# Expert layer of the first block: all slots listed ahead, rows gathered ahead, results stored by slot and collected by token

### What is the reference?

```python
logits = xf @ gate_inp.T                      # 1024 tokens, 16 experts
topv, topi = jax.lax.top_k(logits, 4)
w = jax.nn.softmax(topv, axis=-1)
dense_w = jnp.zeros((n, E)).at[jnp.arange(n)[:, None], topi].set(w)
u = jnp.einsum('nc,ehc->neh', xf, W_up)       # C = 256, H = 448
g = jnp.einsum('nc,ehc->neh', xf, W_gate)
h = jax.nn.silu(g) * u
y = jnp.einsum('neh,ech,ne->nc', h, W_down, dense_w)
```

### What was edited?

All 32 picks of a partition (4 picks of 8 token tiles) get their slot number at once; the slot is split into block and lane, and 32 products of two 0/1 tables list all 47 blocks before the first one is computed. The per-block listing goes. All 47 gathers are issued in a row into a region that holds every block's rows; this region is shared with tensors of earlier stages and with the two tables. The result of a block is copied out of PSUM by VectorE, unscaled, and stored densely by slot in DRAM with an ordinary DMA. After the last store GpSimd gathers, for every tile and pick, 128 rows by the slot numbers (32 gathers), and VectorE adds each, times its share, to `x`. The scatters, `total` and its reload go. The down product has two PSUM banks in place of one.

```diff
@@ gpsimd
-                def gather(b):
-                    pool.wait_ge(id_set, b + 1)
...
-                def scatter(b):
-                    pool.wait_ge(scaled, b + 1)
-                    if b >= 1:
-                        pool.wait_ge(scattered, 16 * b)
-                    pool.indirect_dma_start(out=tables.total[:, :],
...
+                pool.wait_ge(tables.rows_out, 16)
+                pool.wait_ge(ids_set, 1)
+                for b in range(BLOCKS0):
+                    if b >= GATHERS:
+                        pool.wait_ge(xg_in[b % GATHERS], 16 * (b // GATHERS))
+                    pool.indirect_dma_start(out=xg[:, b, :], out_offset=None, in_=tables.rows[:, :],
                                             in_offset=bass.IndirectOffsetOnAxis(ap=ids[:, b:b + 1], axis=0))\
+                        .then_inc(xg_in[b % GATHERS], 16)
+
+                for j in range(4):
+                    pool.wait_ge(y_out[j], 16 * len(range(j, BLOCKS0, 4)))
+                pool.wait_ge(slots_set, 1)
+                pool.wait_ge(turned, BLOCKS0)
+                for t in range(TILES):
+                    for c in range(TOP0):
+                        n = TOP0 * t + c
+                        if n >= GATHERS:
+                            pool.wait_ge(yg_in[n % GATHERS], 16 * (n // GATHERS))
+                        pool.indirect_dma_start(out=yg[:, n, :], out_offset=None, in_=by_slot[:, :],
+                                                in_offset=bass.IndirectOffsetOnAxis(
+                                                    ap=slots[:, TILES * c + t:TILES * c + t + 1], axis=0))\
+                            .then_inc(yg_in[n % GATHERS], 16)
@@ tensor
-                def listing(b):
-                    pe.wait_ge(hit, b + 1)
...
+                pe.wait_ge(tabled, 1)
+                for n in range(PICKS):
+                    if n % (PICKS // 2) == 0:
+                        pe.wait_ge(lanes_hit, n // (PICKS // 2) + 1)
+                    last = pe.matmul(k.ps[:, 4, 0:BLOCKS0], lane_hit[:, n, :], table[:, n, :], start=n == 0,
+                                     stop=n == PICKS - 1)
+                last.then_inc(listed, 1)
...
@@ scalar
+                def store(b):
+                    act.wait_ge(y_ready, b + 1)
+                    act.dma_start(by_slot[b * SLOTS:(b + 1) * SLOTS, :], y[:, b % 4, :]).then_inc(y_out[b % 4], 16)
...
@@ vector
+                dve.memset(k.ps[:, 5, :], 0.0).then_inc(tail_zeroed, 1)
+                dve.memset(chosen_pad[:], 0.0)
+                dve.memset(tally[0][:], 0.0)
+                dve.memset(tally[1][:], 0.0)
...
+                link(shift_add(tally[0], chosen_pad, 1))
+                link(shift_add(tally[1], tally[0], 2))
+                link(shift_add(tally[0], tally[1], 4))
+                link(shift_add(tally[1], tally[0], 8))
+                for c in range(TOP0):
+                    last = dve.scalar_tensor_tensor(out=nth[:, c, :, :], in0=tally[1][:, :, 8:SPAN], scalar=float(c + 1),
+                                                    in1=chosen, op0=ALU.is_equal, op1=ALU.mult)
...
+                link(dve.tensor_tensor(picked[:], nth[:], of_picks(slot), ALU.mult))
+                link(dve.tensor_reduce(slot_f[:].rearrange("p (c t) -> p c t", c=TOP0), picked[:], AX.X, ALU.add))
+                dve.tensor_copy(slots[:], slot_f[:]).then_inc(slots_set, 1)
...
+                link(dve.tensor_tensor(block_hit, wide(block_f[:], BLOCKS0),
+                                       tables.index[:, 0:BLOCKS0].rearrange("p (o b) -> p o b", o=1)
+                                       .broadcast_to([P, PICKS, BLOCKS0]), ALU.is_equal))
+                dve.tensor_tensor(table, block_hit,
+                                  wide(tables.names[:].rearrange("p c t -> p (c t)"), BLOCKS0), ALU.mult).then_inc(tabled, 1)
+                for half in range(2):
+                    some = slice(half * (PICKS // 2), (half + 1) * (PICKS // 2))
+                    dve.tensor_tensor(lane_hit[:, some, :], wide(lane_f[:, some], SLOTS),
+                                      tables.lanes[:].rearrange("p (o s) -> p o s", o=1)
+                                      .broadcast_to([P, PICKS // 2, SLOTS]), ALU.is_equal).then_inc(lanes_hit, 1)
...
+                dve.wait_ge(listed, 1)
+                dve.sem_inc(experts_set, 1)
+                dve.tensor_copy(ids[:], k.ps[:, 4, 0:BLOCKS0]).then_inc(ids_set, 1)
...
+                def out_y(b):
+                    dve.wait_ge(down_done, b + 1)
+                    if b >= 4:
+                        dve.wait_ge(y_out[b % 4], 16 * (b // 4))
+                    dve.tensor_copy(y[:, b % 4, :], k.ps[:, 4 + 3 * (b % 2), 0:C]).then_inc(y_ready, 1)
...
+                for t in range(TILES):
+                    for c in range(TOP0):
+                        n = TOP0 * t + c
+                        dve.wait_ge(yg_in[n % GATHERS], 16 * (n // GATHERS + 1))
+                        link(dve.scalar_tensor_tensor(out=k.x[:, t, :], in0=yg[:, n, :],
+                                                      scalar=shares[:, TILES * c + t:TILES * c + t + 1],
+                                                      in1=k.x[:, t, :], op0=ALU.mult, op1=ALU.add))
```

More of the change, by code:

```diff
@@ L212, in _, with norm_tensors @@
                 norm.split_low(dve)
-def norm_tensors(nc, k, scope):
+def norm_tensors(nc, k, scope, region=None):
     k.norms += 1
-    k.xn = scope.enter_context(nc.sbuf_tensor(f"xn_{k.norms}", [P, TILES, C], F32))
+    if region is not None:
+        k.xn = region[:, XN_AT:XN_AT + TILES * C].rearrange("p (t c) -> p t c", t=TILES)
+    else:
+        k.xn = scope.enter_context(nc.sbuf_tensor(f"xn_{k.norms}", [P, TILES, C], F32))
     k.xt = [scope.enter_context(nc.sbuf_tensor(f"xt{s}_{k.norms}", [P, KC, TOKENS], F32R)) for s in range(2)]
@@ L662 @@
 BLOCKS0_PAD = 48
-CHUNK0 = 8
-ROW = C + E0
 H0T = H0 // P
 H0R = H0 - H0T * P
-WCOLS0 = 2 * KC * H0 + (H0T + 1) * C
-SHIFT = 8192.0
-W0RING, XGRING = 4, 4
+IN0 = 2 * KC * H0
+WCOLS0 = IN0 + (H0T + 1) * C
+W0RING = 4
 W0DMAS = 6
+GATHERS = 8
+PICKS = TOP0 * TILES
+ROUNDER = 12582912.0
+REGION = BLOCKS0 * C
+XN_AT = 3 * TOKENS
+SCRATCH_AT = XN_AT + TILES * C
 class Experts0Tables:
@@ L695, in __init__ @@
         self.weights_in = [sem(f"weights_in{j}") for j in range(W0RING)]
-        self.rows = nc.dram_tensor("e0_rows", (TOKENS + SLOTS, ROW), F32, kind="Internal").ap()
-        self.total = nc.dram_tensor("e0_total", (TOKENS + SLOTS, C), F32, kind="Internal").ap()
+        self.rows = nc.dram_tensor("e0_rows", (TOKENS, C), F32, kind="Internal").ap()
         self.gate_in, self.gate_split, self.routed = sem("gate_in"), sem("gate_split"), sem("routed")
-        self.const_set, self.rows_out, self.total_out = sem("const_set"), sem("rows_out"), sem("total_out")
+        self.const_set, self.rows_out = sem("const_set"), sem("rows_out")
     def fetch_first(self, sp):
@@ L714, in fetch @@
             sp.dma_start(to[:, :, H0T * P:H0], whole[:, :, rest:rest + H0R]).then_inc(weights_in, 16)
-        down, at = self.sources[2][pair], 2 * KC * H0
-        sp.dma_start(self.w[:, ring, at:at + H0T * C], down[:, H0T * C * j:H0T * C * (j + 1)]).then_inc(weights_in, 16)
-        sp.dma_start(self.w[0:H0R, ring, at + H0T * C:], down[H0R * j:H0R * (j + 1), 2 * H0T * C:]).then_inc(weights_in, 16)
+        down = self.sources[2][pair]
+        sp.dma_start(self.w[:, ring, IN0:IN0 + H0T * C], down[:, H0T * C * j:H0T * C * (j + 1)]).then_inc(weights_in, 16)
+        sp.dma_start(self.w[0:H0R, ring, IN0 + H0T * C:], down[H0R * j:H0R * (j + 1), 2 * H0T * C:])\
+          .then_inc(weights_in, 16)
     def prepare(self, pool):
@@ L742, in prepare, with experts0 @@
                            pattern=[[1, E0], [-1, E0]], channel_multiplier=0).then_inc(const_set, 1)
-        pool.iota(self.tokens[:, :, 0], [[P, TILES]], base=-TOKENS, channel_multiplier=1,
-                  allow_small_or_imprecise_dtypes=True).then_inc(const_set, 1)
+        pool.memset(self.steps[:, 0:1], -1.0).then_inc(const_set, 1)
     def write_rows(self, sp, norm):
[L747 to L751, removed]
         sp.wait_ge(norm.normed, TILES)
[L753 to L758, removed]
+        sp.dma_start(self.rows.rearrange("(t p) c -> p t c", p=P), self.k.xn[:]).then_inc(self.rows_out, 16)
+        sp.wait_ge(self.rows_out, 16)
+def experts0(nc, k, io, tables, region):
     sem = lambda what: stage_semaphore(nc, k, f"e0_{what}")
@@ L764, in experts0 @@
         PADDED = E0 + 8 - TOP0
+        SPAN = E0 + 8
         logits = tmp("logits", [P, TILES, PADDED], F32)
@@ L770, in experts0 @@
         wsum = tmp("wsum", [P, TILES], F32)
-        chosen = tmp("chosen", [P, TILES, E0], BF16)
+        chosen_pad = tmp("chosen", [P, TILES, SPAN], BF16)
+        chosen = chosen_pad[:, :, 8:SPAN]
+        tally = [tmp(f"tally{j}", [P, TILES, SPAN], F32) for j in range(2)]
+        nth = tmp("nth", [P, TOP0, TILES, E0], F32)
```

(213 more changed lines are left out.)

50 lines of the change are left out of this document (8 added, 42 removed).

### What does the profiler show before the change?

One profiled execution on the slowest core, in us unless ns is written; L12 is line 12 of the kernel. 1 busy time (PEld: TensorE's weight loads), 2 busy tenths in 40 slices (PEclk: granted clock), 3 DMA queues, 4 the chain that ended last, 5 costly groups with the idle time before them and its releaser, 6 DMA issues. The chain is left out here.

```text
span 1170.3 us, 19404 instructions
## 1 busy us (share of the span) xinstructions
PE 929.5 (79%) x6474; PEld 646.5 (55%) x6487; DVE 696.6 (60%) x1595; ACT 449.4 (38%) x1270; POOL 334.6 (29%) x489
## 2 busy tenths in 40 slices
PE   8897534999999999366878989979968512599997
PEld 4696412656656655245656766767847401355554
DVE  3477776434444342162385585584583398788887
ACT  2342221333333333115876556556420022254453
POOL 0100002444434444244324104114000171244442
PEclk9999656999999999768566669678656755799999
DMA  4000630565554422200102102102001110143341
GB/s 136 5 1 1 189 127 22 142 154 136 129 133 98 94 47 40 65 26 1 38 1 45 31 1 47 30 1 54 22 9 30 33 67 0 68 130 125 123 133 49
DMA packets 85254, 75.58 MB, mean 65 GB/s; under 512 B 49302, under 2 KB 74134, under 8 KB 84918
## 3 DMA queue, kind: packets, MB, share of 16 engines
q1 hardware_dynamic: 76150, 61.82, 18.0%
q0 software_dynamic: 9024, 12.71, 6.3%
HBM read 59.56 MB, written 14.95 MB: 64 GB/s over the span
## 5 line engine op out<-in xcount | busy, mean ns | idle before, releaser
L896 PE MATMUL ps<-e_w,e_xgt 128*128 x376 | 163.7, 559 | 1.4 <-ACT e_xgt L946 1.4
L1553 ACT ACTIVATE a_e<-ps,a_nmax 128x128 f32<-128x128 f32 (+1 forms) x256 | 104.4, 422 | 105.0 <-DVE a_nmax L1628 104.8
L264 PE MATMUL ps<-ident,xn 128*128 128x128 f32 x96 | 23.1, 404 | 119.4 <-DVE xn L246 113.6
L1628 DVE TENSOR_REDUCE a_nmax<-ps 128x2 f32<-128x256 f32 (+1 forms) x128 | 65.3, 553 | 80.6 <-PE ps L1385 80.2
L1399 PE MATMUL ps<-ident,a_e 128*128 128x128 f32 x384 | 83.0, 377 | 28.1 <-ACT a_et L1567 19.1
L917 PE MATMUL ps<-e_w,e_ht 128*128 (+1 forms) x376 | 98.4, 392 | 0.8 <-ACT e_ht L956 0.8
L1860 POOL TENSOR_TENSOR e_wb<-e_staged,one 128x768 bf16<-128x768 f32 x48 | 72.1, 1503 | 88.5 <-PE ps L1953 88.5
L1049 DVE COPY e_id_back<-ps 128x2 f32<-128x2 f32 x47 | 7.5, 160 | 150.4 <-PE ps L875 150.4
L845 POOL DMA_INDIRECT e_total<-e_y,e_ids x47 | 74.5, 1586 | 69.9 <-ACT e_y L964 56.8
L896 PEld LDWEIGHTS ps<-e_w,e_xgt 128*128 128x128 f32 x376 | 64.9, 192 | 53.6 <-issue 53.6
L837 POOL DMA_INDIRECT e_xg<-e_rows,e_ids x47 | 47.9, 1020 | 157.5 <-DVE e_ids L1052 126.9
(11 more groups left out here) (266 smaller groups left out, 1898.4 us busy)
## 6 DMA issues: line engine op xcount, KB each, us to landing
e_staged<-in_e_w SPq DMA_DIRECT2D x48, 384.0 KB, 3.0
e_w<-in_e_gate SPq DMA_DIRECT2D x16, 384.0 KB, 3.4
e_w<-in_e_up SPq DMA_DIRECT2D x16, 384.0 KB, 5.0
e_w<-in_e_down SPq DMA_DIRECT2D x16, 384.0 KB, 5.1
a_de<-a_dg SPq DMA_DIRECT2D x16, 128.0 KB, 3.3
a_blk<-a_de SPq DMA_DIRECT2D x4, 512.0 KB, 3.5
a_dy<-a_inv SPq DMA_DIRECT2D x4, 512.0 KB, 2.6
a_xtri<-a_dy SPq DMA_DIRECT2D x16, 128.0 KB, 3.7
```

The costliest lines, as they stand in the source:

```text
L896: last = pe.matmul(k.ps[:, 2 * (b % 2) + m, 0:H0], xgt[:, b % 2, c, :], w[:, bass.ds(expert_of[b] % W0RING, 1), at:at + H0].rearrange("p a ...
L1553: last = act.activation(e[:, at % 2, i, cols], bank[:, cols], ACT.Exp, bias=nmax[:, kind, head + i, t:t + 1], accum_out=den[:, kind, b % 2 ...
L1628: dve.tensor_reduce(nmax[:, kind, head:head + 2, t], pair[:, :, cols], AX.X, ALU.max, negate=True)\
```

### What were the times without the change?

| what | value |
|---|---|
| time, median of 3 runs | 1173.17 us (1172.34 to 1174.97) |
| the profiled execution: its own time, and its span | 1172.03 us, 1170.3 us |
| TensorE busy, share of the span | 929.5 us, 79% |
| router's logits in hand, last transpose of them | 171.65 us, 0.41 us long |
| first expert product of `experts0` (L896) | 192.61 us |
| 300 to 400 us: TensorE, VectorE, ScalarE, GpSimd busy | 100.00, 43.78, 32.13, 43.01 us |
| the same stretch: granted clock, DMA share | 1.00, 0.50 |
| reload of `x` from `total`: issue to landing | 5.1 us |
| first instruction of the next stage (L238) | 495.13 us |

### What happened to the run time?

Run time went up by 2.6%.

The kernel after the change takes 1206.55 us (median; 1205.36 to 1206.91), beside 1174.07 us for the kernel before in the same comparison: a ratio of 1.0265, 95% interval 1.0225 to 1.0304. It is slower by about 32 us. The profiled execution took 1205.36 us, its span is 1203.6 us (before: 1172.03 and 1170.3).

The account below looks back on a forecast made before the run. The prediction took the stage's middle as bound by TensorE, its head and tail by chains of other engines. Its terms, -10 + 7 + 29 = +26 us, gave 1199 us, with 1188 to 1214 in 8 of 10 cases.

Parts of the forecast that it names:

- The middle is bound by TensorE: Middle of the stage: TensorE busy without a gap; listing costs 0.23 us a block, so 44 blocks win about 10 us.
- Removing scatters, scaling and the single PSUM bank: Middle of the stage: these three hold nothing up, so taking them away wins nothing more.
- The head loses 7 us: Head of the stage: VectorE makes the whole list before the first gather; first ids move from 187.17 to near 194.5.
- the pace that it names: Head, VectorE: 0.96 us for 768 elements, from which the two tables were put at about 8 us.
- The tail grows from 10.5 to about 40 us: Tail of the stage: store, 32 gathers in a row on GpSimd, last add; nothing hides them, 29 us lost.
- the price of a gather: Tail, GpSimd: 1.02 us for each collecting gather, so 33 us for all 32.
- Two terms that the forecast put at 3.5 and 3 us without a row: Tail: copying and storing the last result about 3.5 us (an estimate); last landing and add 3 us.
- The sum of +26 us, 1199 us: Whole kernel: middle -10, head +7 and tail +29 us give +26 us, so 1199 us.
- The way to the other side: Tail gathers issue in about 0.25 us each, head loses only 2 us: about 1169 us; called unlikely, faster by over 0.2% 0.03.

### Why the direction was right and one term too small

The main cause of the loss is the tail. After the last result of the stage is stored, GpSimd starts 32 gathers one after another, 1.25 us apart, and the next stage cannot start before the last of them is added. From the end of the last result's copy to the next stage it took 15.2 us before and 54.1 us after: +39 us, against -10.8 us in the middle and +6.6 us in the head. With the 32 gathers and their adds left out the kernel took 1164.4 us; with the old tail put back behind the new head and middle it took 1170.2 us; the whole change took 1206.6 us, the kernel before 1174.1 (1175.7 beside those two).

Point by point:

- *The middle is bound by TensorE, and the per-block listing costs it 0.23 us, so 10 us are won.* Right. A block went from 6.02 to 5.79 us, and the stretch lost 10.8 us. The forecast read this from the last blocks of the old kernel, which already ran without a listing.
- *Removing scatters, scaling and the single PSUM bank wins nothing more in the middle.* The run with the old scatters and reload put back shows it for the scatters: 5.78 us a block with them. Scaling and the second bank were not tried alone; a block of the old kernel without a listing already took the 5.79 us that a block takes now, which leaves nothing for them to have won.
- *The head loses 7 us, because VectorE now makes the whole list before the first gather.* Right in its mechanism and near in size: the first ids came 6.0 us later, the head grew by 6.6 us. One sum in it was off: the pace that it names, 0.96 us for 768 elements, gives 8.9 us for the two pairs of tables, and not the 8 us stated. They took 7.9, as the wider instructions took less per element (1.72 us for 1504), so this term came out by luck. The tally, the picks and the slot numbers took 6.6 us where 7 were forecast.
- *The tail grows from 10.5 to about 40 us, so 29 us are lost.* The mechanism held, the size did not: this is the step that failed. It lost 39 us, for two reasons. First, the price of a gather was taken from its mean busy time in the old kernel, 1.02 us; there another instruction or a wait always lay between two gathers, so their distance in a row could not be read off. It is 1.25 us: 0.95 busy and 0.30 in which the engine waits for nothing shown. Over 32 gathers that is 40 us and not 33, so 7 us more. Second, the forecast ended the tail at the last add and took the block's end as before. But the end of the block waits for GpSimd's drain, the instruction that closes the block on its queue. It ended 6.5 us after the last gather's work and 3.9 us after VectorE was through; in the old kernel it ended at 489.1, before the reloaded `x` landed near 490.3, and so was hidden. With four more semaphores cleared behind it (0.8 us), the block's end took 9.5 us from the last add to the next stage, against 4.8 us from the landing of `x` before: 4.7 us more. Two terms that the forecast put at 3.5 and 3 us without a row, the last store and the last landing with its add, took 2.5 and 2.4 us and give back 1.6.
- *The sum of +26 us, 1199 us.* Measured +32.5 us, 1206.6, within the range of 1188 to 1214 that was stated, though the tail lost a third more than forecast: the profiled span grew by 33.3 us, which is the forecast's 26, plus the 10 us that the tail's term lacked, less 2.7 us of small gains (0.8 in the middle, 0.4 in the head, 1.5 outside the stage).
- *The way to the other side, gathers that issue in 0.25 us each.* Ruled out by their measured distance of 1.25 us. With half the rows in each gather it was still about 1.2 us, and the time (1208.3 us) could not be told from that of the whole change.

The Trainium skill, page "DMA: Bandwidth & Descriptors", section "Anatomy of one DMA — SWDGE (gpsimd) path", lists descriptor generation as a small and variable part of a DMA's cost: many descriptors can be emitted before the added cost shows. The runs agree as far as rows go: 128 rows in a gather cost GpSimd 947 ns, 64 rows 900 ns.

### What carries over to other kernels?

Work that is moved off a busy engine's loop is worth what that loop's period falls by (0.23 us a block here), but work moved behind the loop's last result is paid in full. Before putting a row of small DMAs behind the last store, price them by the distance of their starts, with the gaps, and by the end of the block that waits for their engine. A scatter under each block cost the middle nothing here (5.78 us a block with it, 5.79 without), since it kept up with the block's period; the same data collected at the end cost 39 us more than the old tail.

### What did the runs show of the hardware that was not expected?

- An indirect gather of 128 rows costs GpSimd 0.95 us and the next starts 0.30 us after its end, with up to eight allowed in flight. That was so with the DMA engines 0.35 busy (the collecting gathers) and 0.70 busy (the early gathers, 200 to 250 us). Half the rows: 0.90 us and the same gap. What the 0.30 us are was not tried.
- GpSimd's drain at the end of the block took 3.9 us with its last gather over 200 us back, and ended 6.5 us after the last gather's work when gathers came right before it (6.0 us after the last scatter's in the kernel before). What fills that time was not tried.
- Clearing 63 semaphores on GpSimd took 4.8 us between the two stages, and no other engine's work shows in that time; 59 took 4.0 us in the kernel before.
